# A four-layer model on one core: layer 2's bias added by GpSimd, layer 3's squares summed as moving data, layer 1's scores in 32x160 pieces

## The chip, the core and the metric

The kernel runs on one core of a Trainium2 chip. The metric is the device time of one execution in microseconds. TensorE is called PE below, its weight loads PEld, VectorE is DVE, ScalarE ACT, GpSimd POOL, and SyncE, which only issues transfers here, SP. All data is float32 unless said otherwise; "f32r" is float32 that PE takes in one pass, while a plain float32 product takes two passes and shows in the trace as two records.

## The reference

The input is 1024 tokens (`T`) of 256 features (`D`). Four layers each add an attention-like part and a feed-forward part to x, both computed from the same layernorm of x:

```python
for layer in range(4):
    xn = layernorm(x)
    x = x + attn[layer](xn) + ffn[layer](xn)
```

Three parts matter here.

- Layer 1's attention: 16 heads of 128 features, rotary positions, scores `q @ k.T` under a window (a query sees itself and the 127 tokens before it), softmax, values, output projection.
- Layer 2's feed-forward: `xn @ bw.T + bias`, where bw is the weight matrix reduced to signs times a scale per row. Its attention part is a gated linear scan with an RMS norm and an output projection.
- Layer 3's feed-forward: `h = silu(gate) * up` with 1024 hidden features, `hn = h * rsqrt(mean(h*h) + eps)` over the hidden features, then `hn @ w_p.T`. Its attention part is a complex linear scan.

## The kernel before

The whole model is one program, written engine by engine, with the order on each engine and all semaphores written by hand. Tokens are cut into 8 tiles of 128 (`NT`) or 2 blocks of 512 (`NB`, `BW`). x stays on chip with tokens on the partitions. There are eight PSUM banks; a planner at the top (`group`) gives each product a bank and counts the semaphores. Layer 0 ends near 191 us of the span, layer 1 runs to about 580 us, layer 2 to about 640 us, layer 3 to the end.

Layer 1 goes head by head. For head h PE runs `head` (L793): it projects q and k of the next head (`project_qk`, split into three f32r products per term in `split_product`, L565 to L567), computes scores, transposes the probabilities (L760), weighs the values (L775, L776), and projects the output (`project_out`, again `split_product`). On odd heads it also projects the values of the next pair of heads (`project_v`). The scores stand in `scores` (L737): a call works on groups g of two token tiles, in bank 2 or 3; head h calls it for group 2 and for group 3, and ends with groups 0 and 1 of head h+1. For each tile t one product takes the 128 queries of the tile as weights and 256 keys (the tile before and the tile itself) as moving data (L746). The first tile has no tile before it and takes 128 keys. DVE then adds the window mask, scales, and takes the row maximum (`row_max`, L1599), ACT exponentiates (L1234). Through heads 0 to 8, DVE also chooses the tokens of seven experts, eight at a time (`take_eight`, L1576 and L1579). DVE's rotary steps are L1589 and L1590, its sums into x L1615.

In layer 2, `tall` (L549) makes the feed-forward product for two token tiles at a time. The bias comes in as a third term: a weight of one row of ones (1x128) times the bias row (1x256), after two terms of 128 rows:

```python
tall(g_ffn2[p], p, lambda t: [(xT[:, k, tok(t)], bwT[:, k, :]) for k in range(KD)]
     + [(ones[0:1, :], rows[:, R_LB:R_LB + D])])
```

All of these are line L555 in the trace. After them PE transposes weights of layer 3 (L944), sums squares for the RMS norm (L982), and waits for `z2_ready` before layer 2's output projection (L555 once more, from lB). On DVE four `add_pair` (L1446) add the feed-forward products to x, then two instructions make z2 (L1790). POOL at this time runs `inverse_deviations(2)`, `rest` of layer 3's input weights (L1994), a sum (L2075), `inverse_deviations(3)`, and, in layer 3, adds the bias of layer 3 to all of x in one instruction (L2080).

Layer 3's hidden features go in 16 units: 8 groups of 128 features for each of two blocks of 512 tokens. Features lie on the partitions. For unit n PE runs `hidden_of(n)` (L996, 8 f32r products), ACT takes silu (L1364), DVE multiplies (`hidden`, L1833), ACT squares (L1371) and rounds (L1374) in `keep_hidden(n)`, and DVE takes the rest (`rest_of_hidden`, L1825). PE then runs `sum_squares(n)` (L1048): the squares of one 128-token tile as 128x128 weights, a column of ones as moving data, four products per unit, accumulated over the units in one bank. `collect(n)` (L1033, 8 f32r products) is the down projection of the unit. The squares live in four buffers, `hsq3[n % 4]`. DVE's `mean_square(b)` (L1847) reads the sums, POOL takes the power -1/2 (L2084), DVE's `add_ffn(b)` (L1801) scales and adds. Woven into the same stretch is the complex scan: DVE and ACT steps on 128x1024 tiles, among them a chain on ACT of Sqrt, Ln and Exp (L1408, L1409, L1411), each with a table load ahead of it. `project_h` (L1062) is its output projection.

## Time and profile before

| what | value |
|---|---|
| three runs | median 754.25 us (753.49 to 759.15) |
| the profiled execution: its time | 751.54 us |
| the profiled execution: its span, first to last instruction | 749.7 us |
| busy share of the span | PE 90%, PEld 70%, DVE 69%, ACT 46%, POOL 42% |
| mean granted TensorE clock | 0.973 of full speed |

A busy share counts the time in which at least one instruction of the engine was under way. A granted clock of 1.00 is PE's higher level (2.4 GHz), 0.5 its lower (1.2 GHz); a stretch in between held both. The profiled execution is 1.84 us longer than its span.

### The profile page before, as it was taken

Reading aid. Unit: us, or ns where it says so; the run is one execution under the profiler, and the core shown is the slowest. Engines: PE = TensorE matmul, PEld = TensorE weight load, DVE = VectorE, ACT = ScalarE, POOL = GpSimd, SP = SyncE. Lnnn points to the kernel's source line nnn. Section 1 sums busy time; section 2 is a strip of 40 time slices with the busy share of each in tenths; the row PEclk is TensorE's granted clock in tenths of the full one; section 3 lists DMA queues with packets and bytes.
Section 4 is the critical chain, followed back from the end, with each engine's and each line's share of the span. In section 5 each row is a group of like instructions: output and inputs, shape, how many; then the busy total and the mean of one; then the engine's idle time right before and its main releaser. Section 6 shows DMA issues by size and latency. Waiting matters only on the chain.

```text
span 749.7 us, 12091 instructions
## 1 busy us (share of the span) xinstructions
PE 671.2 (90%) x4152; PEld 522.2 (70%) x4152; DVE 517.0 (69%) x1059; ACT 347.3 (46%) x748; POOL 314.0 (42%) x254
## 2 busy tenths in 40 slices
PE   4797999999789999999999998989977799869698
PEld 1353555578468888989898987988766446548587
DVE  3348577664689979797979986564455654579783
ACT  2266111120355574756555564653732541396641
POOL 0100588700267567474747578793582110300000
PEclk9999999999999999999999999999989899998989
DMA  9501000000500101010010101004221000100001
GB/s 302 235 1 58 2 1 1 1 1 1 187 32 23 36 21 35 21 35 0 21 35 21 35 22 61 27 25 158 78 61 32 0 0 1 36 0 1 1 1 57
DMA packets 14437, 31.18 MB, mean 42 GB/s; under 512 B 1822, under 2 KB 8445, under 8 KB 13759
## 3 DMA queue, kind: packets, MB, share of 16 engines
q1 hardware_dynamic: 12493, 26.33, 10.3%
q0 software_dynamic: 1536, 3.15, 1.5%
q10 hardware_dynamic: 370, 1.18, 0.6%
q8 instruction: 25, 0.41, 0.2%
q14 instruction: 13, 0.11, 0.0%
HBM read 26.46 MB, written 5.24 MB: 42 GB/s over the span
## 4 chain that ended last, share of the span: by engine, by line
PE 44%; DVE 20%; issue 14%; POOL 12%; ACT 7%; DMA 3%; DVEq 1%; SPq 0%; POOLq 0%; ACTq 0%
PE bank L546 8%; PE bank L555 6%; PE bank L565 5%; PE bank L567 5%; PE bank L566 5%; DVE x L1615 3%; PE bank L746 3%; DVE arena L1599 2%; DVE arena L1590 2%; DVE arena L1589 2%; POOL arena L2000 2%; DVE arena L1576 2%; PE bank L776 1%; POOL arena L1986 1%; PE bank L775 1%
## 5 line engine op out<-in xcount | busy, mean ns | idle before, releaser
L565 PE MATMUL bank<-zone 128*128 128x256 f32 (+1 forms) x408 | 143.6, 352 | 24.8 <-POOL zone L1994 9.9
L567 PE MATMUL bank<-zone 128*128 128x256 f32 (+1 forms) x408 | 133.0, 326 | 0.0
L566 PE MATMUL bank<-zone 128*128 128x256 f32 (+1 forms) x408 | 133.0, 326 | 0.0
L2000 POOL TENSOR_TENSOR arena<-arena 128x512 f32<-128x512 f32 x64 | 81.9, 1280 | 65.6 <-ACT arena L1215 65.6
L565 PEld LDWEIGHTS bank<-zone 128*128 128x128 f32 x408 | 78.7, 193 | 41.2 <-DVE arena L1590 11.1
L2005 POOL TENSOR_TENSOR arena<-arena 128x512 f32<-128x512 f32 x64 | 83.1, 1298 | 27.6 <-DVE arena L1590 18.1
L567 PEld LDWEIGHTS bank<-zone 128*128 128x128 f32 x408 | 78.8, 193 | 6.3
L566 PEld LDWEIGHTS bank<-zone 128*128 128x128 f32 x408 | 79.1, 194 | 4.2
L546 PE MATMUL bank<-xT,arena 128*128 128x512 f32 x160 | 79.3, 636 | 2.0 <-ACT xT L1106 0.8
L1234 ACT ACTIVATE arena<-arena 128x256 f32<-128x256 f32 (+1 forms) x128 | 62.0, 487 | 37.1 <-DVE arena L1599 37.0
L1615 DVE SCALAR_TENSOR_TENSOR x<-bank,arena,x 128x256 f32<-128x256 f32 x128 | 52.9, 471 | 24.9 <-PE bank L567 20.0
L1599 DVE CUSTOM_DVE_ANT_0 arena<-bank,const 128x256 f32<-128x256 f32 (+1 forms) x128 | 46.2, 403 | 25.8 <-PE bank L746 25.5
L746 PE MATMUL bank<-arena 128*128 128x256 f32 (+1 forms) x256 | 60.0, 367 | 0.0
L1963 POOL TENSOR_TENSOR lnw<-lnw,minus_half 128x4 f32<-128x4 f32 x8 | 8.1, 1018 | 123.3 <-DVE lnw L1439 123.3
L1589 DVE TENSOR_TENSOR arena<-bank,arena 64x512 f32<-64x512 f32 x64 | 44.3, 693 | 16.9 <-ACT arena L1215 15.4
L1994 POOL TENSOR_TENSOR zone<-arena,zone 128x512 fp32r<-128x512 f32 (+1 forms) x42 | 44.4, 1064 | 24.6 <-ACT zone L1295 18.9
L546 PEld LDWEIGHTS bank<-xT,arena 128*128 128x128 f32 x160 | 30.0, 200 | 34.8 <-issue 31.8
L776 PE MATMUL bank<-arena 128*128 128x128 f32 x256 | 49.6, 275 | 1.0 <-ACT arena L1202 1.0
L1215 ACT ACTIVATE arena<-bank 128x512 f32<-128x512 f32 x64 | 37.5, 586 | 27.0 <-PE bank L567 27.0
L996 PE MATMUL bank<-zone 128*128 128x512 f32 x128 | 38.8, 452 | 11.0 <-ACT arena L1364 6.5
L746 PEld LDWEIGHTS bank<-arena 128*128 128x128 f32 x256 | 43.6, 190 | 4.7
L775 PE MATMUL bank<-arena 128*128 128x128 f32 x224 | 44.9, 282 | 0.0
(284 smaller groups left out, 1347.1 us busy)
## 6 DMA issues: line engine op xcount, KB each, us to landing
arena<-in_qk SPq DMA_DIRECT2D x16, 256.0 KB, 2.7
arena<-in_tern SPq DMA_DIRECT2D x1, 3072.0 KB, 21.7
arena<-in_wv SPq DMA_DIRECT2D x8, 256.0 KB, 2.7
arena<-in_wo SPq DMA_DIRECT2D x16, 128.0 KB, 2.0
arena<-in_wr SPq DMA_DIRECT2D x1, 1792.0 KB, 10.9
lB<-in_lB SPq DMA_DIRECT2D x1, 1288.5 KB, 24.3
arena<-in_lA SPq DMA_DIRECT2D x1, 1282.5 KB, 15.0
x<-in_x SPq DMA_DIRECT2D x1, 1024.0 KB, 12.6
```

The source lines that it names most:

```text
L546: last = pe.matmul(g.ps, weight(k), act[:, k, b * BW:(b + 1) * BW], start=(k == 0), stop=(k == KD - 1))
L565: pe.matmul(dst, lhi, rhi, start=(n == 0), stop=False)
L566: pe.matmul(dst, lhi, rlo, start=False, stop=False)
L567: last = pe.matmul(dst, llo, rhi, start=False, stop=(n == len(terms) - 1 and not open_end))
L746: last = pe.matmul(ps[2 + g % 2][:, tt * 2 * P + lo:(tt + 1) * 2 * P], qT1[:, tok(t)], kT1[:, t * P - P + lo:t * P + P], start=True, stop= ...
L776: last = pe.matmul(ps[6 + g // 2][:, tok(t % TPB)], v1[:, t, mine], pT1[:, t, 1, :], start=(t == 0), stop=True)
L1234: last = act.activation(S1[:, t, lo:], S1[:, t, lo:], ACT.Exp, scale=-1.0, bias=nmax[:, t:t + 1], accum_out=rsum[:, t:t + 1])
L1589: dve.tensor_tensor(qsin[0:64, j, :], ps[j % 2][64:128, :], sinT[64:128, at], ALU.mult)
L1599: last = dve.tensor_tensor_reduce(S1[:, t, lo:], ps[2 + g % 2][:, tt * 2 * P + lo:(tt + 1) * 2 * P], winmask[:, lo:], -SC1, 3.0e38, ALU.ad ...
L1615: last = dve.scalar_tensor_tensor(out=x[:, t, :], in0=ps[bank][:, tt * D:(tt + 1) * D], scalar=rinv[:, t:t + 1], in1=x[:, t, :], op0=ALU.m ...
L2000: pool.tensor_tensor(qraw[:, j, :], qraw[:, j, :], cosT[:, at], ALU.mult).then_inc(cos_done, 1)
L2005: pool.tensor_tensor((kT1, qT1)[j % 2][:, at], qraw[:, j, :], qsin[:, j, :], ALU.add).then_inc(qk_ready, 1)
```

## The change

Three edits, each in its own place.

1. Layer 2's bias. The third term in `tall` goes. A new tile `bias2` (128x256, the bias repeated on every partition) is loaded by SP behind lD, in place of the one-row `rows` that ACT's queue loaded. POOL adds it to all of x in one instruction, between `inverse_deviations(2)` and `rest` of the input weights, once the layernorm of layer 2 has read x. DVE waits for `bias2_added` before its four `add_pair`.
2. Layer 3's squares. Units 0 to 6 of a block are summed by `sum_features`: 128x32 ones as weights, the 128x512 squares as moving data, each unit into another group of 32 output partitions; four units in a first call, three in a second, which accumulates on the first. ACT copies the result (128x512) into `sum3` (`keep_sum`). `sum_squares(b)` then runs once per block: `sum3` as weights times a column of 1/32, and the squares of the block's last unit as before. There are six square buffers in place of four. On ACT `keep_sum(0)` stands ahead of the Sqrt, Ln, Exp chain; on DVE `mean_square(0)` moves from ahead of that chain's Exp to behind `hidden(8)`.
3. Layer 1's scores. For every tile but the first, the 128x256 product becomes four pieces: 32 queries as weights, each against only the 160 keys that they can see, into their own 32 output partitions.

```diff
@@ scores
-                        lo = P if t == 0 else 0
-                        last = pe.matmul(ps[2 + g % 2][:, tt * 2 * P + lo:(tt + 1) * 2 * P], qT1[:, tok(t)],
-                                         kT1[:, t * P - P + lo:t * P + P], start=True, stop=True)
+                        if t == 0:
+                            last = pe.matmul(ps[2][:, P:2 * P], qT1[:, 0:P], kT1[:, 0:P], start=True, stop=True)
+                            continue
+                        for i in range(4):
+                            rows_out, at = slice(32 * i, 32 * i + 32), tt * 2 * P + 32 * i
+                            last = pe.matmul(ps[2 + g % 2][rows_out, at:at + P + 32], qT1[:, t * P + 32 * i:t * P + 32 * i + 32],
+                                             kT1[:, t * P - P + 32 * i:t * P + 32 * i + 32], start=True, stop=True)
@@ layer 2, PE
-            pe.wait_ge(rows_loaded, 16)
...
-                tall(g_ffn2[p], p, lambda t: [(xT[:, k, tok(t)], bwT[:, k, :]) for k in range(KD)]
-                     + [(ones[0:1, :], rows[:, R_LB:R_LB + D])])
+                tall(g_ffn2[p], p, lambda t: [(xT[:, k, tok(t)], bwT[:, k, :]) for k in range(KD)])
@@ layer 2, POOL (behind inverse_deviations(2)) and DVE (ahead of add_pair)
+            pool.wait_ge(xn_ready, 3 * NT)
+            pool.wait_ge(bias2_loaded, 16)
+            pool.tensor_tensor(x, x, bias2.unsqueeze(1).to_broadcast([P, NT, D]), ALU.add).then_inc(bias2_added, 1)
...
+            dve.wait_ge(bias2_added, 1)
@@ layer 3, PE
+            def sum_features(b, late):
+
+                g, first_unit = g_sq3[b], b * NI + 4 * late
+                if not late:
+                    reuse(g)
+                units = range(first_unit, first_unit + 4 - late)
+                pe.wait_ge(hsq_ready, units[-1] + 1)
+                for j, n in enumerate(units):
+                    last = pe.matmul(g.ps[32 * j:32 * j + 32, :], ones[:, 0:32], hsq3[n % RING3], start=(not late), stop=(late or j == 3),
+                                     skip_group_check=True)
+                last.then_inc(g.full_sem if late else hsq_used, 1)
+
+            def sum_squares(b):
+
+                n, g = (b + 1) * NI - 1, g_ms3[b]
+                reuse(g)
+                pe.wait_ge(*g_sq3[b].ready)
+                pe.wait_ge(hsq_ready, n + 1)
+                for m, (part, weight) in enumerate(((sum3, const[:, C_32ND:C_32ND + 1]), (hsq3[n % RING3], ones[:, 0:1]))):
+                    for tt in range(TPB):
+                        last = pe.matmul(g.ps[:, tt:tt + 1], part[:, tok(tt)], weight, start=(m == 0 and tt == 0),
+                                         stop=(m == 1 and tt == TPB - 1), skip_group_check=True)
+                last.then_inc(g.full_sem, 1)
@@ layer 3, ACT
+            def keep_sum(b):
+                act.wait_ge(*g_sq3[b].full)
+                act.activation(sum3, g_sq3[b].ps, ACT.Copy).then_inc(g_sq3[b].ready_sem, 1)
...
             keep_hidden(7)
+            keep_sum(0)
             act.wait_ge(cplx, 5)
...
             keep_hidden(UNITS - 1)
+            act.wait_ge(*g_ms3[0].full)
+            keep_sum(1)
```

PE's order in layer 1, at the end of the prelude, where the scores of groups 0 and 1 of head 0 stand behind the values (L565 to L567 are `split_product`, L746 `scores`, L844 a transpose). Before:

```order
L565 MATMUL bank<-zone 128x256
L566 MATMUL bank<-zone 128x256
L567 MATMUL bank<-zone 128x256
L746 MATMUL bank<-arena 128x128
L746 MATMUL bank<-arena 128x256 x3
L844 MATMUL bank<-const,arena 7x128 x8
```

And now (L570 to L572 are `split_product`, L751 and L755 `scores`, L853 the transpose):

```order
L570 MATMUL bank<-zone 128x256
L571 MATMUL bank<-zone 128x256
L572 MATMUL bank<-zone 128x256
L751 MATMUL bank<-arena 128x128
L755 MATMUL bank<-arena 32x160 x12
L853 MATMUL bank<-const,arena 7x128 x8
```

Three products of 256 columns became twelve of 160, between the same neighbours.

PE's order at the end of layer 3, from `hidden_of(15)` on (L996 `hidden_of`, L1048 `sum_squares`, L1033 `collect`, L1062 `project_h`). Before:

```order
L996 MATMUL bank<-zone 128x512 x8
L1048 MATMUL bank<-const,arena 128x1 x4
L1033 MATMUL bank<-zone 128x256 x8
L1048 MATMUL bank<-const,arena 128x1 x4
L1033 MATMUL bank<-zone 128x256 x8
L1062 MATMUL bank<-lD,arena 128x256 x4
L1048 MATMUL bank<-const,arena 128x1 x4
L1033 MATMUL bank<-zone 128x256 x8
L1062 MATMUL bank<-lD,arena 128x256 x8
L1048 MATMUL bank<-const,arena 128x1 x4
L1033 MATMUL bank<-zone 128x256 x8
L1062 MATMUL bank<-lD,arena 128x256 x4
```

And now (L1003 `hidden_of`, L1040 `collect`, L1078 `project_h`, L1055 `sum_features`, L1067 `sum_squares`):

```order
L1003 MATMUL bank<-zone 128x512 x8
L1040 MATMUL bank<-zone 128x256 x16
L1078 MATMUL bank<-lD,arena 128x256 x4
L1040 MATMUL bank<-zone 128x256 x8
L1055 MATMUL bank<-arena,const 32x512 x3
L1078 MATMUL bank<-lD,arena 128x256 x8
L1067 MATMUL bank<-const,arena 128x1 x8
L1040 MATMUL bank<-zone 128x256 x8
L1078 MATMUL bank<-lD,arena 128x256 x4
```

Four times four small products became three wide ones and eight small ones; `sum_squares` still stands right ahead of the last `collect`.

ACT's order around the Sqrt of the complex scan (L1371 square and L1374 rounding of units 6 and 7, L1408 Sqrt, L1409 Ln). Before:

```order
L1371 ACTIVATE arena<-arena 128x512 [waits hsq_used,hid_ready]
L1374 ACTIVATE zone<-arena 128x512 [waits hid3_used]
L1371 ACTIVATE arena<-arena 128x512 [waits hsq_used,hid_ready]
L1374 ACTIVATE zone<-arena 128x512 [waits hid3_used]
L1408 ACT_TABLE_LOAD
L1408 ACTIVATE arena<-arena 128x1024 [waits cplx]
```

And now (L1387 square, L1390 rounding, L1394 `keep_sum`, L1429 Sqrt):

```order
L1387 ACTIVATE arena<-arena 128x512 [waits hsq_used,hid_ready]
L1390 ACTIVATE zone<-arena 128x512 [waits hid3_used]
L1387 ACTIVATE arena<-arena 128x512 [waits hsq_used,hid_ready]
L1390 ACTIVATE zone<-arena 128x512 [waits hid3_used]
L1394 ACTIVATE arena<-bank 128x512 [waits bank7_full]
L1429 ACT_TABLE_LOAD
L1429 ACTIVATE arena<-arena 128x1024 [waits cplx]
```

One copy out of PSUM, with a wait for PE's second `sum_features`, now stands ahead of the table load of the Sqrt.

## Rows read from the trace of the kernel before

**Rows 1.** The page's chain that ended last, shares of the span by engine

```profile
PE 44%; DVE 20%; issue 14%; POOL 12%; ACT 7%; DMA 3%; DVEq 1%; SPq 0%; POOLq 0%; ACTq 0%
```

**Rows 2.** Stretches: us, busy of PE, PEld, DVE, ACT, POOL, then clock, DMA share, GB/s

```profile
352.00:393.00 41.00, 40.24 (x268) 35.94 (x267) 35.62 (x84) 24.48 (x65) 25.48 (x22) 1.00 0.08 26
616.00:632.00 16.00, 15.65 (x79) 9.90 (x77) 5.04 (x6) 2.47 (x3) 0.52 (x1) 1.00 0.00 1
704.00:719.00 15.00, 10.56 (x34) 8.57 (x35) 14.96 (x17) 4.73 (x9) 0.00 (x0) 0.67 0.01 2
719.00:749.00 30.00, 27.14 (x175) 24.63 (x174) 16.51 (x25) 7.69 (x14) 1.01 (x1) 0.99 0.10 36
```

**Rows 3.** The chain that ended last, whole span, shares by line

```profile
by line: issue 13.8%; PE bank L546 8.0%; PE bank L555 6.2%; PE bank L565 5.1%; PE bank L567 4.5%; PE bank L566 4.5%; DVE x L1615 2.7%; PE bank L746 2.6%; DVE arena L1599 2.0%; DVE arena L1590 2.0%; DVE arena L1589 1.9%; POOL arena L2000 1.7
```

**Rows 4.** The chain in time, two heads of layer 1: start, us, what

```profile
369.00 0.69 DVE arena L1590
...
378.51 1.52 PE bank L746 x8
...
388.52 0.86 PE bank L746 x4
...
391.52 0.88 PE bank L746 x4
```

**Rows 5.** The chain in time, layer 0: 16 products of 128x32 weights between wide ones

```profile
76.52 1.72 PE bank L546 x4
78.23 1.02 PE bank L659 x32
79.25 1.93 PE bank L546 x4
```

**Rows 6.** Line L659's weight loads there: ns min/median/max, first and last start

```profile
L659 PEld LDWEIGHTS bank<-arena x32: 105/110/113, 78.2 to 78.9; 128*32 128x32 f32 x32
```

**Rows 7.** The chain in time, layers 0 and 2, line L555 and what follows it

```profile
157.36 31.20 PE bank L555 x144
...
615.37 13.56 PE bank L555 x48
...
629.03 0.69 DVE x L1446
629.72 2.40 DVE arena L1790 x2
...
632.16 2.01 PE bank L555 x8
```

**Rows 8.** Timeline, layers 2 and 3: start, us, instruction, [idle before <- releaser]

```profile
602.18 1.27 POOL L1994 TENSOR_TENSOR zone<-lD,zone 128x512 fp32r<-128x512 f32 x1 [10.06 <-ACT zone L1326]
...
629.76 1.90 PE L982 MATMUL bank<-const,arena 128*128 128x1 f32 x16
...
648.32 4.65 POOL L2080 TENSOR_TENSOR x<-x,arena 128x2048 f32<-128x2048 f32 x1 [1.50 <-DVE arena L1442]
```

**Rows 9.** The chain in time, layer 3: one unit's `sum_squares`

```profile
682.98 0.79 PE bank L1048 x8
```

**Rows 10.** The page's group of an ACT copy of a PSUM bank: busy, mean ns

```profile
L1215 ACT ACTIVATE arena<-bank 128x512 f32<-128x512 f32 x64 | 37.5, 586 | 27.0 <-PE bank L567 27.0
```

**Rows 11.** Timeline, layer 3, around the Sqrt chain and in block 1

```profile
694.81 1.28 ACT L1408 ACT_TABLE_LOAD   x1
...
699.54 0.16 DVE L1847 TENSOR_SCALAR arena<-bank 128x4 f32<-128x4 f32 x1
...
701.94 1.23 DVE L1918 TENSOR_TENSOR arena<-arena 128x1024 f32<-128x1024 f32 x1 [2.24 <-ACT arena L1411]
...
712.96 2.08 PE L996 MATMUL bank<-zone 128*128 128x512 f32 x4 [3.29 <-DVE arena L1833]
...
726.14 0.69 DVE L1833 TENSOR_TENSOR arena<-bank,arena 128x512 f32<-128x512 f32 x1
...
729.84 2.01 PE L996 MATMUL bank<-zone 128*128 128x512 f32 x8
```

More of the change, by code:

```diff
@@ L106, in build @@
         const = sb("const", C_COS)[:, :]
-        rows = sb("rows", R_END, parts=1)[:, :]
+        bias2 = sb("bias2", D)[:, :]
         lB = sb("lB", B_END)[:, :]
@@ L444, in build @@
         g_gu3 = [(group(silu_ready, FIRST[2 * (n % 2)]), group(hid_ready, FIRST[2 * (n % 2) + 1])) for n in range(UNITS)]
-        g_ms3 = [group(ms3_ready, SUMS[2]) for _ in range(NB)]
+        g_sq3, g_ms3 = [group(hsq_kept, SUMS[3])], [group(ms3_ready, SUMS[2])]
+        g_sq3.append(group(hsq_kept, SUMS[2]))
+        g_ms3.append(group(ms3_ready, SUMS[2]))
         g_down3, g_out3 = [None] * NB, [None] * (NT // 2)
@@ L1038, in collect @@
                     last.then_inc(hid3_used, 1)
-            def sum_squares(n):
-                b, q = divmod(n, NI)
-                g = g_ms3[b]
-                if q == 0:
+            def sum_features(b, late):
+                g, first_unit = g_sq3[b], b * NI + 4 * late
+                if not late:
                     reuse(g)
-                pe.wait_ge(hsq_ready, n + 1)
-                for tt in range(TPB):
-                    last = pe.matmul(g.ps[:, tt:tt + 1], hsq3[n % 4][:, tok(tt)], ones[:, 0:1], start=(q == 0 and tt == 0),
-                                     stop=(q == NI - 1 and tt == TPB - 1), skip_group_check=True)
-                if q == NI - 1:
-                    last.then_inc(g.full_sem, 1)
-                else:
-                    last.then_inc(hsq_used, 1)
+                units = range(first_unit, first_unit + 4 - late)
[8 more added lines that the diff above has]
+                pe.wait_ge(*g_sq3[b].ready)
+                pe.wait_ge(hsq_ready, n + 1)
+                for m, (part, weight) in enumerate(((sum3, const[:, C_32ND:C_32ND + 1]), (hsq3[n % RING3], ones[:, 0:1]))):
[3 more added lines that the diff above has]
+                last.then_inc(g.full_sem, 1)
             hre, him = c3[5], c3[8]
@@ L1068, in _ @@
                 if n < AHEAD:
-                    sum_squares(n - 2)
                     if n >= 4:
                         collect(n - 4)
+                    if n in (6, 8):
+                        sum_features(0, n == 8)
                 elif n == AHEAD:
-                    for m in range(n - 2, NI):
-                        sum_squares(m)
                     for m in range(n - 4, NI):
                         collect(m)
+                    sum_squares(0)
                 elif n > NI + 2:
-                    sum_squares(n - 3)
+                    if n == NI + 5:
+                        sum_features(1, False)
                     collect(n - 3)
-            sum_squares(UNITS - 3)
             collect(UNITS - 3)
@@ L1084, in _ @@
             project_h(0)
-            sum_squares(UNITS - 2)
             collect(UNITS - 2)
+            sum_features(1, True)
             project_h(1)
             project_h(2)
-            sum_squares(UNITS - 1)
+            sum_squares(1)
             collect(UNITS - 1)
@@ L1098, in _ @@
             act.dma_start(const, dram["const"]).then_inc(const_loaded, 16)
-            act.dma_start(rows, dram["rows"]).then_inc(rows_loaded, 16)
             def keep_xT(layer, blocks=range(NB)):
@@ L1368, in keep_hidden @@
                 act.wait_ge(*g_gu3[n][1].ready)
-                if n >= 4:
-                    act.wait_ge(*given_back(hsq_used, n - 4, g_ms3))
-                act.activation(hsq3[n % 4], hid3[:, n % 4, :], ACT.Square).then_inc(hsq_ready, 1)
+                if n >= RING3:
+                    b, q = divmod(n - RING3, NI)
+                    act.wait_ge(*((hsq_used, b + 1) if q < 4 else g_sq3[b].full if q < NI - 1 else g_ms3[b].full))
+                act.activation(hsq3[n % RING3], hid3[:, n % 4, :], ACT.Square).then_inc(hsq_ready, 1)
                 if n >= RING3:
@@ L1915, in _ @@
             times(xi, re, gi)
-            mean_square(0)
             dve.wait_ge(cplx_act, 7)
@@ L1921, in _ @@
             hidden(8)
+            mean_square(0)
             after(k)
@@ L2168 @@
            np.pad(a["L1_ffn_expert_bias"], (0, P - ER))[:, None]]
-    rows = a["L2_ffn_bias"][None]
+    bias2 = np.tile(a["L2_ffn_bias"], (P, 1))
     bias3 = np.tile(a["L3_attn_b_out"], (P, 1))
```

16 lines of the change are left out of this document (10 added, 6 removed).

## The prediction, made before the changed kernel was run

> **What bounds the kernel now.** Three views were read, in this order: the page's chain that ended last, to see which engine the end hangs on; the stretches, to see which engine is full where a part is changed; then the chain and the timeline inside those stretches. PE is the largest share of the chain, 44%, with DVE at 20% [rows 1]. But the three parts lie in different regimes. In two heads of layer 1, PE is busy 40.24 of 41.00 us and DVE 35.62, so both are nearly full, and the chain goes back and forth: a DVE rotary step at 369.00, then PE for 22 us [rows 2, 4]. In layer 2, PE is busy 15.65 of 16.00 us at full clock and alone carries the chain [rows 2, 7]. In layer 3 up to 719 us DVE is full (14.96 of 15.00) and PE waits; after it PE is full again (27.14 of 30) [rows 2]. So a saving on PE counts whole in layer 2 and late in layer 3, in part in layer 1, and not at all early in layer 3.
>
> **The price of a section of narrow products.** The edits to layers 1 and 3 stand on one unknown: products with 32 columns of weights, four at a time. Layer 0 has such products (L659, 16 of 128x32 weights with 128 moving columns), between wide ones of 512 columns, and the row of it is the best witness there is [rows 5]. A pass of 512 columns takes 1.72/4 = 0.43 us, so one of 128 takes 0.1075. The 16 products are 32 passes; one after another they would take 3.44 us. They took 1.02. So four do run side by side: 8 rounds x 0.1075 = 0.86 us of data, and 0.16 us more on the way in. On the way out the next four wide passes take 1.93 in place of 1.72, another 0.21. A section of narrow products between wide ones therefore costs 0.37 us beside its data. Next to the split products of layer 1 no row shows it; the bounds are 0 and twice that, 0.74. I take 0.37, the nearest row, and layer 2's one-row term supports it: six passes there take 13.56/8 = 1.70 us where six at 0.217 (31.20/144) would be 1.30, again 0.4 per switch [rows 7]. The Trainium skill, TensorEngine Tiling (Array Packing), Key Properties, says that changing the tiling mode, not just the tile, drains the engine. By that rule the zero bound is out, since the neighbours of the pieces are full-array products here too; both rows above agree with it, and no run here shows it beside split products.
>
> **Layer 1's scores.** Per head PE spends 1.52 + 0.86 + 0.88 = 3.26 us on L746: one call with the groups 0 and 1, and two calls of two tiles each [rows 4]. A piece of 160 columns takes 0.134 us a pass, so a tile's four pieces, in two rounds, take 0.27 where a product of 256 columns took 0.43. That is the saving, 0.16 a tile; the switch eats it. A call of two tiles becomes 0.37 + 0.54 = 0.91 us, against 0.86 and 0.88: slightly slower. The call of four tiles has its first tile unchanged (0.22), then 0.37 + 3 x 0.27 = 1.18, together 1.40 against 1.52. Per head 3.22 against 3.26, so 0.05 us less. How much of that reaches the end: the chain holds 2.6% of 749.7 us on L746, 19.5 us, out of 16 x 3.26 = 52.2, or 37% [rows 3]. 16 x 0.05 x 0.37 = 0.3 us less. With a free switch it would be 1.16 a head, 6.9 us in all; with the double price 1.06 a head more, 6.3 us in all.
>
> **Layer 2's bias.** The 48 passes from 615.37 take 13.56 us. The 16 one-row passes go, and with them the switches. The 32 that stay run, as in layer 0, at 0.217: 6.93 us, so 6.6 us less [rows 7]. The lower bound of the gain is from the short run at 632.16, 8 passes in 2.01, which gives 8.04 and 5.5 less. What is late next: DVE's last addition (0.69) and z2 (2.40) would then end at 615.4 + 6.9 + 0.1 + 3.1 = 625.5; on PE, the transposes (0.8 between 628.93, where the last bias pass ends, and 629.76) and the sums of squares (1.90) end at 625.0 [rows 7, 8]. z2 still comes last, as before, and the output projection moves by the full 6.6. The addition moves to POOL: 128x2048, as layer 3's bias, 4.65 us. POOL stands idle for 10.06 us before 602.18, in which it fits; what is queued behind it, the rest of the input weights, waits for ACT anyway; and DVE's additions wait for the PE passes that begin only at 615.37. It costs nothing. Without that cover it would cost up to 4.65 us. The new transfer of 128 KB is queued on SP right behind the loads of the start, two layers' work before it is read, and costs nothing.
>
> **Layer 3's squares.** A unit's four small products take 0.79 us on PE [rows 9]. A call of `sum_features` takes 2 passes x 0.43 + 0.37 = 1.23, and the new `sum_squares`, with twice the products, 1.58. In block 0 I count the PE gain as nothing, since DVE and ACT are what is waited for: DVE waits 2.24 us for ACT at 701.94, and PE then waits 3.29 us for DVE at 712.96 [rows 11]. In block 1, from 713 on, PE sets the pace. Ahead of `hidden_of(15)`, four units' sums (3.16) give way to one call (1.23): 1.93 less. DVE allows it, for the product which that unit waits for is done at 726.83, 3.0 us ahead of 729.84 [rows 11]. Behind it, four sums (3.16) give way to 1.23 + 1.58: 0.35 less. Together 2.3. Two things are added on the path in front. `keep_sum(0)`, a copy of a PSUM bank, 0.59 us [rows 10], stands ahead of the Sqrt table load at 694.81; Ln, Exp and DVE's step at 701.94 queue behind it, and PE waits for DVE next, so 0.6 counts whole. It also waits for the late call of PE; that has the time of the removed sums to come early, so I take no further wait, with 1.2 us, one call, as the other bound. `mean_square(0)`, 0.16 us, leaves DVE's idle time ahead of 701.94 for a place behind `hidden(8)`, where DVE is full: 0.2. So 2.3 - 0.8 = 1.5 us less; bounds are 3.1 less, if block 0 hides both, and 0.3 less, if the late call is waited for.
>
> **The sum.** 6.6 + 1.5 + 0.3 = 8.4 us less. The profiled execution took 751.54 us (span 749.7), so it becomes 743.1. The median of the runs shown lies 2.7 us above that execution; the same 8.4 us off 754.25 gives 745.8 us, 1.1% less.
>
> **Rivals.**
> - *The switch is free beside the split products.* Layer 1 then gives 6.9 us in place of 0.3: 739.2 us. For it: the split products are short passes with waits between them, which may cover a drain. Against it: both rows of a switch show one. Chance 0.2.
> - *The loads of the pieces are not hidden, and the kernel is slower.* Each piece needs its own weight load, 110 ns [rows 6], where a 256-column product hid it. If a round of four cost load and data one after the other, 0.110 + 0.134 = 0.244, a tile would take 0.49, a head 0.37 x 3 + 0.22 + 7 x 0.49 = 4.76, which is 1.5 us more than 3.26. PE's idle time is only 0.76 us in two heads [rows 2], 0.38 in one, so 1.1 us x 16 = 18 us would show; layer 3's calls lose 0.2 each, 0.9 in all. 745.8 + 0.3 + 18 + 0.9 = 765 us. It decides against the change from 0.9 us more per head on (0.38 + 8.7/16). Against it: on layer 0 the 32 loads all start within 0.8 us (78.2 to 78.9), while the products run. The Trainium skill, TensorE: Matmul & The Clock Gate, The mechanism, says that a weight load overlaps running products only when its row group differs; here all four pieces share all rows, so by that rule the loads would stand bare and this rival's time would come out. The trace of layer 0 does not agree with it. Chance 0.1.
> - *Layer 2's gain is half.* If the sums of squares or z2 take the place of the bias passes, about 3 of the 6.6 us are left: 749.4 us. For it: z2 and PE's sums end within half a us of each other by my count. Against it: both move along with what precedes them. Chance 0.12.
>
> **How the numbers follow.** The forecast holds 0.58, with a range of its own from 743.5 to 748.5 (the bounds of layers 2 and 3, and some of layer 1). About 1% is what a measurement can tell from no change here; that is 7.5 us, so the line is at 746.7. Of the forecast's 0.58, some 0.40 lies below it and 0.18 within 1%. With the free switch (0.2) faster has 0.60; with half of layer 2 (0.12) the same has 0.30; slower has 0.10. The range takes in the free switch below, 739, and above it the half gain and layer 1 at the double price (745.8 + 0.3 + 6.3 = 752.4), 752. Left out is the slower rival and some of the tails.
>
> **What would show it.** Layer 2: no one-row passes, about 7 us of L555 in one piece, POOL's addition early, within the 10 us of idle time ahead of the rest of the input weights. Layer 1: pieces four at a time at some 0.27 us a tile, with a gap ahead of and behind each call; pairs of heads still 41 us apart. 39.8 or less would show a free switch, 43 bare loads. Layer 3: `sum_features` near 1.2 us, `keep_sum(0)` of 0.6 ahead of the Sqrt, PE waiting for nothing behind `hidden_of(12)`. The prediction is wrong if layer 2 ends less than 5 us earlier against the end of layer 1, or if the heads' spacing moves by over 1 us.

## The result, and the profile after

The changed kernel takes 751.38 us, the median of 20 runs (748.45 to 754.42). The kernel before takes 754.89 in the same set (20 runs, 752.99 to 759.15). The ratio is 0.9947, with a 95% interval from 0.9931 to 0.9964. That is 4.0 us less by the ratio (3.5 between the medians) where 8.4 were forecast: the sign was right, the size was not. Below, a gain in us beside a ratio is worked out from the ratio.

The chain that ended last breaks off after 4% of the span in the profile of after, so it can't be set beside [rows 1, 3]. Places that both programs pass serve in its stead. All times are from the profiled executions, in us: the first column is a start, each other the time from one place's start to the next one's. The places are DVE's `find_rows` in layer 1, the last row maximum of layer 1, the weight transposes ahead of layer 2's feed-forward, layer 2's sums of squares, layer 3's first product with `lD`, the Sqrt table load, and GpSimd's last power.

| | `find_rows` at | to last row maximum | to transposes | to layer 2's squares | to `lD` | to Sqrt load | to last power |
|---|---|---|---|---|---|---|---|
| before | 449.4 | 109.7 | 54.9 | 15.7 | 24.9 | 40.2 | 48.8 |
| after | 450.0 | 117.2 | 57.2 | 9.2 | 25.0 | 42.1 | 45.1 |

Layer 2 gives 6.5 us, where 6.6 were forecast. Layer 3 gives 3.7 in its second block and loses 1.9 in its first. What eats the gain is the second column: 7.5 us more in the end of layer 1. The columns tell where time moved, not the result: the execution traced of before (751.54 us) was faster than any of the 20 above, that of after (753.78) slower than its median, so they add up to 2.2 us more.

What the stretches of after say (us, busy of PE, PEld, DVE, ACT, POOL, clock, DMA share, GB/s):

```profile
352.00:393.00 41.00, 39.75 (x358) 33.93 (x350) 35.81 (x83) 24.76 (x66) 25.67 (x22) 1.00 0.08 26
450.00:526.00 76.00, 68.19 (x585) 60.13 (x578) 41.98 (x111) 38.42 (x96) 53.80 (x47) 0.98 0.20 65
526.00:580.00 54.00, 41.67 (x308) 35.12 (x307) 26.76 (x69) 23.55 (x64) 29.92 (x28) 0.87 0.24 62
```

and the same two later stretches of before:

```profile
450.00:526.00 76.00, 70.69 (x487) 64.36 (x486) 43.14 (x113) 39.26 (x98) 53.81 (x47) 1.00 0.21 69
526.00:580.00 54.00, 42.63 (x252) 36.84 (x252) 28.69 (x74) 24.48 (x65) 29.99 (x28) 0.93 0.21 56
```

For PE the numbers behind x are records; a plain float32 product has two, one a pass. In the pair of heads of [rows 2], PE and DVE are as full as before, with 358 records for 268. From 450 on, PE and DVE are both less busy, though PE has 98 records more up to 526: something makes both wait.

One line per kernel gives the pace of heads 0 to 8. It is DVE's search for the largest eight, with its first and last start; first before, then after:

```profile
L1576 DVE MAX8 arena<-arena x18: 1209/1214/1218, 230.8 to 402.8; 7x8 f32<-7x1024 f32 x18
```
```profile
L1599 DVE MAX8 arena<-arena x18: 1210/1214/1217, 232.4 to 403.4; 7x8 f32<-7x1024 f32 x18
```

172.0 us became 171.0 over 8.5 heads: 0.1 us less a head, 0.05 forecast. So the pieces do no harm there. The price of their section (a call with its changes of mode in and out) is right too. The timeline of after, around one call of two tiles:

```profile
496.70 0.40 PE L572 MATMUL bank<-zone 128*128 128x512 f32 x1
497.02 0.43 PEld L755 LDWEIGHTS bank<-arena 128*32 128x32 f32 x16 [0.37 <-issue]
497.02 0.75 PE L755 MATMUL bank<-arena 128*32 128x160 f32 x16
...
497.71 0.50 PE L570 MATMUL bank<-zone 128*128 128x512 f32 x1
...
498.04 0.39 PE L571 MATMUL bank<-zone 128*128 128x512 f32 x1
...
498.27 0.39 PE L572 MATMUL bank<-zone 128*128 128x512 f32 x1
```

From 496.70 to 497.71 are 1.01 us. 0.23 of it is the product ahead (the spacing at 498.04 and 498.27), and the product behind takes 0.50 for 0.39: together 0.89 us (1.01 - 0.23 + 0.11), where 0.91 was forecast. The rule that a change of tiling mode drains the engine (the Trainium skill, TensorEngine Tiling (Array Packing), Key Properties) agrees with that.

Heads 0 to 9 run in a loop on PE and GpSimd; heads 10 to 15 are written out behind it, because there GpSimd also issues indirect DMAs: 16 that send token rows to the experts, beside heads 11 to 13, and 16 that gather the experts' rows, beside heads 14 and 15. This is the timeline of after in head 15. GpSimd is POOL, L2057 is a gather, L755 the pieces of the scores, L1622 the row maximum, L1249 the exponential, L769 the transposes of probabilities:

```profile
559.64 1.04 POOL L2057 DMA_INDIRECT arena<-y_rows,arena  x1
...
561.12 0.42 DVE L1622 CUSTOM_DVE_ANT_0 arena<-bank,const 128x256 f32<-128x256 f32 x1 [0.35 <-PE bank L755]
...
561.47 0.75 PE L755 MATMUL bank<-arena 128*32 128x160 f32 x16
...
566.88 0.42 DVE L1622 CUSTOM_DVE_ANT_0 arena<-bank,const 128x256 f32<-128x256 f32 x1 [4.99 <-remote]
...
567.70 0.51 ACT L1249 ACTIVATE arena<-arena 128x256 f32<-128x256 f32 x1 [3.76 <-issue]
...
568.81 1.00 POOL L2057 DMA_INDIRECT arena<-y_rows,arena  x1 [0.31 <-issue]
568.84 0.42 PEld L769 LDWEIGHTS bank<-const,arena 128*128 128x128 f32 x4 [3.26 <-issue]
568.84 0.66 PE L769 MATMUL bank<-const,arena 128*128 128x128 f32 x4 [3.07 <-issue]
...
571.07 0.60 ACT L1219 ACTIVATE arena<-bank 128x512 f32<-128x512 f32 x1 [1.97 <-remote]
```

The same place in before:

```profile
557.52 1.03 PE L746 MATMUL bank<-arena 128*128 128x256 f32 x4
...
558.53 1.00 POOL L2033 DMA_INDIRECT arena<-y_rows,arena  x1 [0.31 <-issue]
558.75 0.42 DVE L1599 CUSTOM_DVE_ANT_0 arena<-bank,const 128x256 f32<-128x256 f32 x1 [0.85 <-PE bank L746]
```

In before, DVE takes the row maximum 0.2 us after the scores' end. In after, the scores end at 562.22 and the row maximum starts at 566.88. "Remote" says that the semaphore DVE waits for was raised then, long after any instruction that raises it had ended. By the kernel's text ACT then waits for DVE (3.76 us) and PE for ACT (3.07), though the profile names nobody for these two waits, and so the head stands still.

The trace also holds the time of each semaphore update. Set beside the end of the product that makes it, PE's updates give this (late means by over 0.3 us; for up to 8 of the 611 or 621 in a kernel, most of them in the written-out heads, product and update could not be paired and are left out; the instructions that wait for those started within 0.05 us of the product's end or followed on their engine without idle time):

```
kernel   late updates of PE, the largest, where
before   0 of 621
after    13 of 611, 6.2 us, products that end from 453 to 570, none in the loop
```

All thirteen lie in stretches in which GpSimd issues indirect DMAs. Paired in the same way, no update of DVE, ACT or GpSimd is late in either trace. Loads of code don't go with them either: the nearest instruction packets around head 15 start at 549.7 and 574.0, and ten of the thirteen late updates, both of those over 5 us among them, have none between product and update.

### The profile page after: what moved, and what is told of

It is laid out like the page before. It is cut to its first block and busy times, and to the rows that moved or that the text cites. A ratio compares the mean times of both kernels' runs of the same rounds, so it can differ in the third digit from the quotient of the medians.

```text
span 751.9 us, 13272 instructions
## 1 busy us (share of the span) xinstructions
PE 661.3 (88%) x4740; PEld 496.2 (66%) x4740; DVE 522.0 (69%) x1059; ACT 348.9 (46%) x750; POOL 319.6 (42%) x255
## 5 line engine op out<-in xcount | busy, mean ns | idle before, releaser
L570 PE MATMUL bank<-zone 128*128 128x256 f32 (+1 forms) x408 | 143.1, 351 | 25.6 <-DVE arena L1613 8.3
L572 PE MATMUL bank<-zone 128*128 128x256 f32 (+1 forms) x408 | 134.6, 330 | 0.0
L570 PEld LDWEIGHTS bank<-zone 128*128 128x128 f32 x408 | 80.2, 197 | 48.0 <-issue 16.5
L572 PEld LDWEIGHTS bank<-zone 128*128 128x128 f32 x408 | 80.4, 197 | 6.4
L571 PEld LDWEIGHTS bank<-zone 128*128 128x128 f32 x408 | 80.5, 197 | 3.6
L1249 ACT ACTIVATE arena<-arena 128x256 f32<-128x256 f32 (+1 forms) x128 | 62.1, 487 | 42.0 <-DVE arena L1622 32.8
L1622 DVE CUSTOM_DVE_ANT_0 arena<-bank,const 128x256 f32<-128x256 f32 (+1 forms) x128 | 45.7, 403 | 31.5 <-PE bank L755 21.9
L1612 DVE TENSOR_TENSOR arena<-bank,arena 64x512 f32<-64x512 f32 x64 | 44.4, 693 | 18.7 <-ACT arena L1230 17.1
L1003 PE MATMUL bank<-zone 128*128 128x512 f32 x128 | 38.9, 445 | 18.2 <-DVE arena L1857 10.2
L785 PE MATMUL bank<-arena 128*128 128x128 f32 x256 | 50.5, 280 | 1.3 <-ACT arena L1217 1.3
L784 PE MATMUL bank<-arena 128*128 128x128 f32 x224 | 45.9, 287 | 2.2 <-ACT arena L1219 2.2
L1003 PEld LDWEIGHTS bank<-zone 128*128 128x128 f32 x128 | 25.2, 211 | 30.8 <-DVE arena L1857 14.4
L1613 DVE TENSOR_TENSOR arena<-bank,arena 64x512 f32<-64x512 f32 x64 | 43.7, 684 | 0.8
```

The costliest lines, as they stand in the source:

```text
L570: pe.matmul(dst, lhi, rhi, start=(n == 0), stop=False)
L571: pe.matmul(dst, lhi, rlo, start=False, stop=False)
L572: last = pe.matmul(dst, llo, rhi, start=False, stop=(n == len(terms) - 1 and not open_end))
L784: pe.matmul(ps[6 + g // 2][:, tok(t % TPB)], v1[:, t - 1, mine], pT1[:, t, 0, :], start=True, stop=False)
L785: last = pe.matmul(ps[6 + g // 2][:, tok(t % TPB)], v1[:, t, mine], pT1[:, t, 1, :], start=(t == 0), stop=True)
L1003: last = pe.matmul(g.ps, weight, part[:, k, b * BW:(b + 1) * BW], start=(k == 0 and m == 0), stop=(k == KD - 1 and m == 1))
```

## The experiments

They were made in four batches. "Before" below is the kernel before as it ran beside them; kernels of different batches are compared by their ratios to it. The last table puts their traces together.

**Without pieces, and the pieces alone, in the loop, behind it.** `e1` undoes the edit to the scores, `e2` makes it alone:

```diff
-                        if t == 0:
-                            last = pe.matmul(ps[2][:, P:2 * P], qT1[:, 0:P], kT1[:, 0:P], start=True, stop=True)
-                            continue
-                        for i in range(4):
...
+                        lo = P if t == 0 else 0
+                        last = pe.matmul(ps[2 + g % 2][:, tt * 2 * P + lo:(tt + 1) * 2 * P], qT1[:, tok(t)],
+                                         kT1[:, t * P - P + lo:t * P + P], start=True, stop=True)
```

`e5` takes whole products where h is a number (the written-out heads), `e6` where it is the loop's register:

```diff
+                        if isinstance(h, int):
+                            last = pe.matmul(ps[2 + g % 2][:, tt * 2 * P + lo:(tt + 1) * 2 * P], qT1[:, tok(t)],
+                                             kT1[:, t * P - P + lo:t * P + P], start=True, stop=True)
+                            continue
```

Expected of e1: 

> The change without its edit to layer 1's scores: they are whole products again. In the changed kernel layer 2 gained 6.6 us, as forecast, but the tail of layer 1 (the heads that are written out behind the loop, 450 to 580 us) lost some 8 us, with DVE's row maxima waiting up to 5 us behind scores that had long been done. Theory A (the pieces cost that tail, by the code that they add or by their late release): 7 to 9 us less than the kernel before, and the last row maximum at 559 us again. Theory B (the loss comes of something else in the change, or of the granted clock alone): about as the whole change, 3.5 us less than the kernel before, last row maximum at 565 or later.

Expected of e2: 

> The kernel before with the edit to layer 1's scores alone. The prediction's term: 0.3 us less. Theory A (the pieces cost the tail of layer 1): 3 to 8 us more than the kernel before, last row maximum at 563 to 568 us, where it was 559. Theory B (another edit, or the clock): within 1 us of the kernel before.

Expected of e5: 

> The whole change, but with the pieces only in the heads that run in the loop (0 to 9), and whole products in those written out behind it (10 to 15). Theory A1 (longer code of the written-out heads is what costs): 8 to 9.5 us less than the kernel before, as without pieces or up to 1 us better, since heads 0 to 8 gained 1.1 us with them. Theory A2 (pieces cost the same in any head, by their release or the switch): some 60% of the loss stays, 5 to 6 us less than the kernel before.

Expected of e6: 

> The whole change, but with the pieces only in the heads written out behind the loop (10 to 15). Theory A1 (longer code there): as the whole change or 1 us worse, 2.5 to 3.5 us less than the kernel before, with the last row maximum 7 to 9 us later against find_rows than before. Theory A2 (the same in any head): 40% of the loss, 6 to 7 us less than the kernel before.

Measured, as ratios to before (756.19 us): e1 745.97 us, 0.9873 [0.9841, 0.9906]; e2 760.12 us, 1.0058 [1.0034, 1.0083]; e5 745.90 us, 0.9873 [0.9843, 0.9903]; e6 750.79 us, 0.9930 [0.9905, 0.9954]. So the pieces cost 0.6% alone and 0.7% within the change (0.9947 against 0.9873), 4 to 6 us. By the times all of it lies in the six written-out heads: e5 is as fast as e1, e6 as slow as the whole change. The waits of DVE from 530 to 580 say where (what was waited for: us in total, times, longest). The first rows of e2, then of e5:

```profile
DVE arena L1603 <- remote: 7.1, 2, 5.1
DVE arena L1603 <- PE bank L750: 6.8, 4, 3.8
```
```profile
DVE x L1643 <- issue: 6.4, 4, 4.8
DVE zone L1634 <- ACT zone L1228: 4.7, 2, 3.7
DVE arena L1782 <- ACT arena L1323: 4.6, 2, 2.5
DVE arena L1627 <- PE bank L752: 4.1, 2, 3.9
```

With pieces the row maxima (L1603) wait 7.1 us for late updates; with whole products the row maxima (L1627) have no such row.

**The gathers off GpSimd.** "Written out" could mean longer code, or what stands beside it. `e7` is the whole change with the gathers as plain DMAs on SP's queue, behind waits that keep their order against the heads; `e8` is the same without pieces. Both leave out the choice of rows: they fetch fixed ones, so the experts' part of x is another.

```diff
@@ SP
+            def fetch_rows(ns):
+                for n in ns:
+                    sp.dma_start(got[n // NT][:, n % NT, :], y_rows[(n % NT) * (P - 1):(n % NT) * (P - 1) + P, :]).then_inc(gathered[n // TPB], 16)
...
+            fetch_rows(range(0, 4))
+            sp.wait_ge(qk_ready, (SPLIT + 1) * 4 + 2)
+            fetch_rows(range(4, 8))
...
@@ GpSimd
             def fetch_rows(ns):
-                for n in ns:
-                    pool.indirect_dma_start(got[n // NT][:, n % NT, :], None, y_rows, bass.IndirectOffsetOnAxis(idx[:, n:n + 1], 0),
-                                            bounds_check=SLOTS, oob_is_err=False).then_inc(gathered[n // TPB], 16)
+                pass
```

Expected of e7: 

> The whole change, with the last sixteen transfers that gather the experts' rows (issued by GpSimd as indirect DMAs beside heads 14 and 15) turned into plain ones on SP's queue, of the same size and behind the same work; they fetch fixed rows, so the experts' part of x is another. In the runs so far PE's semaphore updates come up to 6.3 us after the product that makes them has ended, only in the heads written out, only beside indirect DMAs, and with pieces far more than without (before: not one over 0.3 us). Theory D (GpSimd's issuing of indirect DMAs holds up PE's updates when PE runs many small products): from 530 us on no update is late by over 0.5 us, and this kernel is at most 2 us slower than the same with whole products (e8). Theory A1 (the written-out code with its many instructions): the late updates stay, up to 5 us, and it is 4 to 6 us slower than e8.

Expected of e8: 

> The control of e7: whole products in the scores and the same plain transfers for the last gather (fixed rows). Both theories: no late update, within 2 us of the change without pieces (about 9 us less than the kernel before); it is there to be compared with e7.

Measured against before (756.46 us): e7 736.78 us, 0.9732 [0.9703, 0.9762]; e8 735.04 us, 0.9713 [0.9684, 0.9742]. With the gathers off GpSimd the pieces cost 1.7 us by the medians, which the intervals don't tell from zero. The traces have 2.6 us from `find_rows` to the last row maximum (107.2 and 104.6), where the sends are still indirect, and nothing behind it (52.4 in both). PE's written-out code in e7 is as long as in the whole change. In e7 six updates are late, all between 452 and 501, beside the sends that were left on GpSimd; from 530 on none is, and the row maximum of head 15 follows the scores at once:

```profile
553.71 0.75 PE L766 MATMUL bank<-arena 128*32 128x160 f32 x16
...
554.69 0.42 DVE L1633 CUSTOM_DVE_ANT_0 arena<-bank,const 128x256 f32<-128x256 f32 x1 [1.00 <-PE bank L766]
```

The length of the code by itself is out. That e8's median is 11 us below e1's was not expected: the 16 gathers cost that when GpSimd issues them. Its rotary steps and weights wait behind 1.3 us for each; moving them (e11 below) gives some 4 of the 11, and where the rest comes from was not separated.

**Fewer instructions.** In the written-out heads `e9` takes two column groups of 64, `e10` two slices of 128 moving columns with whole weights. The edit of e10:

```diff
+                        if isinstance(h, int):
+                            for i in range(2):
+                                at = tt * 2 * P + P * i
+                                last = pe.matmul(ps[2 + g % 2][:, at:at + P], qT1[:, tok(t)], kT1[:, t * P - P + P * i:t * P + P * i],
+                                                 start=True, stop=True)
+                            continue
```

Expected of e9: 

> The whole change, with two column groups of 64 (64 x 192 pieces) in place of four in the heads written out; pieces of 32 in the loop as in the change. Half the extra instructions. If the number of small products beside the indirect DMAs decides: a third of the loss or less, 7 to 9 us less than the kernel before, late updates of up to 2 us. If any product in column groups does it: as the whole change, 3 to 5 us less than the kernel before.

Expected of e10: 

> The whole change, with whole 128 x 128 weights and the moving columns cut into two slices of 128 in the heads written out: as many instructions as e9, but no column groups. If the number of instructions decides: late updates as in e9. If column groups are needed: no late update beyond those without pieces, 8 to 10 us less than the kernel before.

Measured against before (756.46 us): e9 745.63 us, 0.9860 [0.9832, 0.9888]; e10 746.71 us, 0.9865 [0.9838, 0.9892]. Both are as fast as without pieces. Two products to a tile cost nothing, in column groups or not, so column groups (of 64) by themselves are not enough. Expected of e9 were 7 to 9 us less than before; its ratio gives 10.6.

**The other two edits alone, and GpSimd's order.** `e3` is before with layer 2's bias alone, `e4` with layer 3's squares alone, each with the lines of the change's diff and no others. `e11` (pieces in the loop) and `e12` (no pieces) move the gathers:

```diff
-            beside_head(SPLIT, HEAD1, between=lambda: fetch_rows(range(4, 8)))
-            fetch_rows(range(8, 2 * NT))
-            rest_of_wo(H1 - 1)
+            beside_head(SPLIT, HEAD1)
+            fetch_rows(range(4, 12))
+            rest_of_wo(H1 - 1)
+            fetch_rows(range(12, 2 * NT))
```

Expected of e3: 

> The kernel before with the edit to layer 2's bias alone. The prediction's term: 6.6 us less (bounds 5.5 and 6.6). The rival (z2 or the sums of squares take the place of the bias passes): 3 us less. The whole change without pieces was some 9 us less, where the terms of the bias and the squares say 8.1 together.

Expected of e4: 

> The kernel before with the edit to layer 3's squares alone. The prediction's term: 1.5 us less (bounds 0.3 and 3.1). If block 1 gives as much as the changed kernel's trace shows behind the Sqrt (4 us) and block 0 costs 1: 3 us less.

Expected of e11: 

> The change with pieces in the loop alone (as e5), and GpSimd's indirect gathers beside head 14 moved: none between the rotary steps of that head, the third to sixth four behind them, the rest of head 15's output weights ahead of the last four. In e8 the same gathers off GpSimd were worth 10 us. If that came from GpSimd's own order (the rotary steps and the output weights waited behind 1.3 us for each gather): 2 to 6 us less than e5. If from the gathers themselves or their fixed rows: as e5, 10 us less than the kernel before.

Expected of e12: 

> As e11, but with whole products in every head (as e1). Compared with e11 it tells what the pieces in the loop are worth: by the prediction's term 0.2 us (ten heads), by the earlier traces of e1 and e5 at find_rows 2 us.

Measured against before (755.26 us): e3 751.62 us, 0.9940 [0.9918, 0.9962], 4.5 us less; e4 752.62 us, 0.9969 [0.9946, 0.9992], 2.3 us less; e11 742.21 us, 0.9813 [0.9785, 0.9840]; e12 744.61 us, 0.9838 [0.9811, 0.9866]. e11 is the fastest kernel of this study that computes all of the reference: its median is 13 us below before's and about 4 below e5's. What pieces in the loop are worth is not told by times: the intervals of e11 and e12 overlap, and `find_rows` starts between 446 and 451 us in kernels with and without them. The pace of heads 0 to 8 tells it: 171.0 to 171.1 us with pieces (after, e2, e5, e11), 171.8 to 172.3 without (before, e1, e3, e4, e12).

**Number or groups, indirect or any DMA.** `e13` cuts the scores of the written-out heads into four slices of 64 moving columns with whole weights, `e14` is the whole change with the gathers as plain DMAs of fixed rows, like e7's, but issued by GpSimd (`pool.dma_start`) at the old places.

Expected of e13: 

> As e10, but the moving columns cut into four slices of 64 in the heads written out: as many PE instructions as the change's pieces, whole 128 x 128 weights, no column groups. Their data and loads cost PE at most twice the whole product's time, 0.4 us more a tile. Theory N (the number of PE instructions beside the indirect DMAs decides): late updates of 4 us and more beside the gathers again, ten or more of them, find_rows to last row maximum 115 us or more, where it was 110 with two slices and 117 with pieces. Theory G (column groups of 32 are needed): at most the few late updates of e1 and e10, 110 to 113 us.

Expected of e14: 

> The whole change, with the sixteen gathers still issued by GpSimd at the same places, but as plain DMAs of fixed rows (the experts' part of x is another). If GpSimd's issuing of any DMA holds up PE's updates beside the pieces: as the whole change, late updates of 4 us and more from 550 on, and at least 4 us slower than e7 (736.8). If only indirect ones do: no late update over 0.5 us from 530 on, within 2 us of e7.

Measured against before (754.54 us): e13 756.06 us, 1.0011 [0.9989, 1.0034]; e14 737.77 us, 0.9792 [0.9775, 0.9809]. e14 settles the late updates: GpSimd issues sixteen DMAs, through the queue of the indirect ones and with as many packets (768 from 530 on in both), and no update from 530 on is late. It is the indirect ones. The last eight, in e14's timeline:

```profile
551.96 4.29 POOL L2057 DMA_DIRECT2D arena<-y_rows  x8
```

The times say less: e14's median is 1 us above e7's, its ratio 0.6% above, and e14 has no partner with whole products, so what pieces cost beside GpSimd's plain DMAs was not measured. e13 does not settle the pieces. It is slow, but in part by work: PE is busy 74.50 of 76 us, and DVE waits for the products themselves. Its views, the stretch and then two waits from 530 to 580:

```profile
450.00:526.00 76.00, 74.50 (x574) 70.47 (x574) 41.67 (x109) 37.44 (x93) 53.80 (x47) 1.00 0.20 65
```
```profile
DVE arena L1628 <- PE bank L756: 13.1, 5, 4.9
...
ACT arena L1225 <- remote: 3.4, 1, 3.4
```

Only five of its updates are late, and of its scores' none by over 1.3 us, where the whole change has four of 1.4 to 4.5. So the number of instructions alone is not it. But the slices also run at less than half the pace of the pieces (16 records in 1.9 us where the pieces take 0.75), so whether the pace or the column groups of 32 decide is open.

The traces together (us; late updates of PE with the largest):

```
          find_rows  to last row max  to transposes  to squares   late updates
before      449.4        109.7            54.9          15.7       0
after       450.0        117.2            57.2           9.2       13, 6.2
e2          447.3        116.9            56.0          15.7       16, 6.3
e6          448.8        115.7            58.0           9.2       14, 6.3
e1          448.6        110.1            58.2           9.2       2, 3.8
e5          446.6        109.7            58.6           9.2       3, 2.4
e9          448.2        110.3            58.3           9.2       6, 4.1
e10         449.8        110.3            58.3           9.2       4, 3.8
e3          446.3        109.7            58.3           9.2       2, 3.8
e4          447.9        109.7            58.5          15.7       2, 3.8
e11         446.5        106.1            61.2           9.2       4, 4.4
e12         450.7        106.1            64.1           9.2       4, 4.5
e7          447.8        107.2            52.4           9.2       6, 1.6
e8          451.3        104.6            52.4           9.2       0
e13         449.7        119.8            57.7           9.2       5, 5.5
e14         446.1        109.9            52.8           9.2       4, 1.7
```

Each trace is one execution. That of e3 (747.19 us) was the fastest of its eight, that of e12 (749.68) the slowest of its six, so their rows stand for those executions alone.

## Where the prediction was wrong, and where it was right

The step that failed is the term of layer 1's scores. Layer 2's term came out in its stage, though alone it gave less; layer 3's stayed inside its bounds, by two errors that partly cancel.

**Layer 2's bias: 6.6 us forecast, 6.5 measured in its stage.** The one-row passes are gone and what follows moved up as worked out. The timeline of after, with the row that answers to [rows 7]:

```profile
602.77 4.52 POOL L2098 TENSOR_TENSOR x<-x,bias 128x2048 f32<-128x2048 f32 x1 [1.50 <-DVE arena L1465]
612.55 1.30 POOL L2018 TENSOR_TENSOR zone<-lD,zone 128x512 fp32r<-128x512 f32 x1 [5.26 <-ACT zone L1341]
...
625.75 7.17 PE L560 MATMUL bank<-arena,xT 128*128 128x256 f32 x32 [0.74 <-ACT arena L1349]
...
633.63 2.48 DVE L1814 SCALAR_TENSOR_TENSOR arena<-arena,lB 128x1024 f32<-128x1024 f32 x2
633.65 1.90 PE L989 MATMUL bank<-const,arena 128*128 128x1 f32 x16
```

7.17 us in one piece for 13.56; the addition takes 4.52 us of GpSimd's idle time, with 5.26 us to spare; z2 comes behind as before. Alone (e3) the edit gave 4.5 us (2.9 to 6.2). In its trace the stage is 6.5 us shorter, and 1.7 come back at once: layer 2's output projection takes 8.86 us there, 7.17 in before and after, for a stretch at the lower clock falls on it. The stretches of that projection, e3's and then after's (columns as above):

```profile
626.00:635.00 9.00, 8.86 (x32) 7.18 (x32) 4.10 (x16) 0.74 (x2) 1.02 (x1) 0.81 0.00 0
```
```profile
636.00:644.00 8.00, 7.21 (x33) 6.06 (x33) 4.79 (x18) 0.85 (x2) 1.02 (x1) 1.00 0.01 2
```

A mean granted clock of 0.81 against 1.00, that is, some of it at 1.2 and the rest at 2.4 GHz. In before and after the slow stretch comes later, on products behind the projection. So e3's time stands between the forecast and the rival of the half gain. In this execution the clock takes something back, not z2 or the sums of squares. That it does so in e3's median is argued, not shown: the eight executions of e3 have a mean granted clock of 0.950 to 0.959, those of before beside them 0.957 to 0.968, but only the fastest of the eight was traced. In e2, which keeps the bias passes, that projection's stretch is as long as in e3 (26.4 and 26.5 us to `lD`), so a slow stretch can fall there without the edit too.

**Layer 3's squares: 1.5 us forecast, 2.3 (0.6 to 4.1) measured (e4), inside the bounds.** Both halves of the term were off. In the second block the gain is 3.7 to 4.3 us, not 2.3. In the first, `keep_sum(0)` waited for the late call of PE, which I had taken as the other bound and not as the value (timeline of after, with one stretch):

```profile
698.22 1.82 PE L1055 MATMUL bank<-arena,const 128*32 128x512 f32 x6
...
700.11 0.60 ACT L1394 ACTIVATE arena<-bank 128x512 f32<-128x512 f32 x1 [1.28 <-PE bank L1055]
700.73 1.28 ACT L1429 ACT_TABLE_LOAD   x1
...
727.80 1.07 PE L1055 MATMUL bank<-arena,const 128*32 128x512 f32 x8
```
```profile
698.20:700.10 1.90, 1.90 (x8) 0.32 (x8) 0.73 (x2) 0.63 (x2) 0.00 (x0) 0.58 0.00 0
```

and the same call and copy in e1:

```profile
691.30 1.06 PE L1051 MATMUL bank<-arena,const 128*32 128x512 f32 x6
```
```profile
692.61 0.58 ACT L1390 ACTIVATE arena<-bank 128x512 f32<-128x512 f32 x1
```

0.6 and 1.28 are the 1.9 us by which the Sqrt load came later. In e1 the copy waited for nothing and the loss was 0.5. The late call took 1.82 in after, at a granted clock of 0.58, mostly the lower level, and 1.06 in e1 at 1.00: whether the copy waits hangs on where the slow stretch falls. A call of `sum_features` in the second block takes 1.07, forecast 1.23. `hidden_of(15)` comes 3.1 us earlier behind the Sqrt load (35.0 to 31.9), of which 2.1 are the sums that went; the last 1 us I did not trace.

**Layer 1's scores: 0.3 us less forecast, 4 to 6 us more measured. This is the step that failed.** The section's price was right (0.37 forecast; 0.89 less 0.54 of data is 0.35), and heads 0 to 8 gained 0.1 us each. Wrong was the multiplication, "16 x 0.05 x 0.37": it took all sixteen heads as alike, by rows from two heads of the loop. Five of the six that are written out (11 to 15) run beside GpSimd's indirect DMAs, where with pieces many of PE's updates come late; that the indirect gathers are needed for it is shown by e7 and e14, how they do it is not. Nothing in the trace of before showed it; that GpSimd's DMAs stood beside these heads was there to be read, and was not. The loss lies near the upper bound of 6.3 us that the double switch price gave, but that is luck: the switch had its single price.

**Rivals.** The free switch is out (0.89 us a section). Bare loads are out as well: the sixteen loads of 110 ns go by in 0.43 us beside the products (the same timeline at 497.02), so the rule that loads overlap only where row groups differ (the Trainium skill, TensorE: Matmul & The Clock Gate, The mechanism) does not hold here, and heads kept their pace.

**The sum.** Without the pieces, the two terms left, 8.1 us, give 746.2 us. e1 measured 745.97, but that they agree this closely is luck: beside its own before (756.19) e1 gained 9.6 us (7.1 to 12.0), and the two edits alone, e3 and e4, add up to 6.8. The intervals allow 8.1 in both and don't tell them apart.

## What to carry to other kernels

A saving that is worked out from one turn of a loop holds for the turns that look like it; look up what the other engines do beside each of them, the DMAs that GpSimd issues above all. Beside indirect DMAs, keep products long: in this kernel two to a tile cost nothing, four column groups did. The best version here takes pieces in the loop alone and keeps the gathers from standing between GpSimd's rotary steps: 742.21 us.

## What was not expected of the hardware

- PE's semaphore updates came up to 6.3 us after the recorded end of their product, and PE's own later products were recorded in between. It took indirect DMAs issued by GpSimd; with plain ones of the same size in their place, from GpSimd or from SP, no update beside them was late. The recorded end of a product is computed and not observed (the Trainium skill, Perfetto Trace Analysis, Tensor Engine Instruction (MATMUL, LD_WEIGHTS)), so the products themselves may have been late, or the updates alone: the trace does not tell. Nor was it tried whether recording the trace takes part.
- Kernels with whole products have two to four such late updates in head 15 too, up to 4.5 us. The profiled execution of before has none, and its stretch from the last row maximum to the transposes is 3.3 us or more shorter than in e1, e3 and e4 (54.9 against 58.2 to 58.5). That is about the 2.7 us by which this execution lay below the median.
- One gather costs GpSimd 1.3 us as an indirect DMA, start to start, and 0.54 us as a plain one (eight in 4.29 us in e14); with the gathers on SP's queue the median is 11 us lower (e8 against e1).
